# A Mamba block with routed experts: preparation four to five steps earlier, sums three steps behind the scans

## The edit

LAG goes from 2 to 3. Nearly all of the preparation moves to lower part numbers: the transposes of x from 4.5 to 0.5, the input projection from 5.5 to 1.5, the convolution from 7.5 to 4, z from 8.5 to 5.5, the projection from 9.5 to 7, dt of half 0 from 11 to 8.5 and of half 1 from 14 to 10.5, bT from 10.5 to 9.5 and behind dt of half 0, the exponential and logarithm of half 0 from 11.5 to 9. The normalisation of x moves from 2.5 of the same turn to 14 of the turn before. The Silus of conv and of z, which stood together at 8, stand at 4.5 and 5.5. The copies of y, the x1 sum (xb), the second moments and some scatters move half a step to a step later. In PE's functions (left out at the "..." of the diff) the parts take the same new numbers.

```diff
--- before.py
+++ after.py
@@ -28,7 +28,7 @@
 PAIRS = STATES // 2
 STEPS = HALVES * PAIRS
 AHEAD = 2
-LAG = 2
+LAG = 3
 H_RING = 4
 
 DECAY_SLOT = tuple(k % 3 for k in range(STEPS - 1)) + (1,)
@@ -47,17 +47,17 @@
 RING = 4
 
 RANK_PART = 4.75
-PREPARE = ([(4.5, f"xT{b}") for b in range(CH_B)]
-           + [(5.5 + h / 2, f"in{h}{b}") for h in range(HALVES) for b in range(CH_B)]
-           + [(7.5 + h / 2, f"conv{h}{b}") for h in range(HALVES) for b in range(CH_B)]
-           + [(8.5 + h / 2, f"z{h}{b}") for h in range(HALVES) for b in range(CH_B)]
-           + [(9.5, f"proj{b}") for b in range(CH_B)]
-           + [(10.5, f"bT{b}") for b in range(CH_B)]
-           + [(11 + 3 * h, f"dt{h}{b}") for h in range(HALVES) for b in range(CH_B)]
+PREPARE = ([(0.5, f"xT{b}") for b in range(CH_B)]
+           + [(1.5 + h / 2, f"in{h}{b}") for h in range(HALVES) for b in range(CH_B)]
+           + [(4 + h / 2, f"conv{h}{b}") for h in range(HALVES) for b in range(CH_B)]
+           + [(5.5 + h / 2, f"z{h}{b}") for h in range(HALVES) for b in range(CH_B)]
+           + [(7, f"proj{b}") for b in range(CH_B)]
+           + [(8.5 + 2 * h, f"dt{h}{b}") for h in range(HALVES) for b in range(CH_B)]
+           + [(9.5, f"bT{b}") for b in range(CH_B)]
            + [(15, f"du0{b}") for b in range(CH_B)])
-SCAN = [(6, f"du1{b}") for b in range(CH_B)] + [(12.5, f"yT0{b}") for b in range(CH_B)]
+SCAN = [(6.5, f"du1{b}") for b in range(CH_B)] + [(12.5, f"yT0{b}") for b in range(CH_B)]
 FINISH = ([(3.5, f"yT1{b}") for b in range(CH_B)] + [(5, f"out{b}") for b in range(CH_B)]
-          + [(6.5 + b / 2, f"xb{b}") for b in range(CH_B)]
+          + [(7.5 + b / 2, f"xb{b}") for b in range(CH_B)]
           + [(12, f"hT{b}") for b in range(CH_B)]
           + [(13.5, f"hR{b}") for b in range(CH_B)] + [(14.5, f"logit{b}") for b in range(CH_B)])
 ROUTE = [(RANK_PART, "rank0"), (RANK_PART, "rank1")]
@@ -70,7 +70,7 @@
 ROW_OF_T = BLK * RUN_OF_T
 SKEW = BLK // NEAR * (NEAR * ROW_OF_T + NEAR * RUN_OF_T)
 
-SCATTER_STEP = (5, 6, 6, 7, 7, 8, 8, 8)
+SCATTER_STEP = (5, 6, 7, 7, 8, 8, 9, 9)
 
 LAST_HC = (11, 13, 15)
 PARTS = [n / 2 for n in range(2 * STEPS)]
@@ -450,6 +450,7 @@
                     sp.dma_start(x_sb[:, :, :], x_v[(i + 2) % CHUNKS]).then_inc(s_x, 16)
                 if prepare:
                     store_c_rows(i + 1)
+                    store_diagonals(i + 1)
                 if finish:
                     rows = rows_of_chunk(f)
 
@@ -466,7 +467,6 @@
                     if not is_last(f):
                         gate_rows()
                 if prepare:
-                    store_diagonals(i + 1)
                     sp.wait_ge(s_crows, 16 * (i + 2))
                 for pair in range(PAIRS):
                     if prepare:
@@ -691,25 +691,25 @@
                     act.copy(duT[:, half, b * BLK_B:(b + 1) * BLK_B, :].rearrange("p k c -> p (k c)"), src).then_inc(s_duT, 1)
 
             def early_part(j, k):
-                if k == 9.5:
+                if k == 8:
                     inverse_std(j, mv, s_mv, s_lnv, s_rstd)
+                if k == 14:
+                    normalise(j, x_sb, x_sb, mv, shift, s_shift, s_xn)
 
             def prepare_part(j, k, banks):
-                if k == 2.5:
-                    normalise(j, x_sb, x_sb, mv, shift, s_shift, s_xn)
-                if k == 4.5:
+                if k == 0.5:
                     if not known(j, 3):
                         act.wait_ge(s_logit, 2 * (j - 2))
                     for b in range(CH_B):
                         src, at = take(banks, f"xT{b}"), bass.ds(j * CH_B + b, 1)
                         act.activation(hT[:, b * SEQ:(b + 1) * SEQ], src, ACT.Identity, scale=mod_cols[:, 1, at],
                                        bias=mod_cols[:, 0, at]).then_inc(s_hT, 1)
-                if k in (5.5, 6):
-                    half = int(2 * (k - 5.5))
+                if k in (1.5, 2):
+                    half = int(2 * (k - 1.5))
                     for b in range(CH_B):
                         src = take(banks, f"in{half}{b}")
                         act.copy(xin[:, half, b, PAD:], src).then_inc(s_xin, 1)
-                if k == 8:
+                if k == 4.5:
                     if not known(j, 2):
                         act.wait_ge(s_yg, 4 * (j - 1))
                     for half in range(HALVES):
@@ -717,19 +717,20 @@
                             src = take(banks, f"conv{half}{b}")
                             act.activation(u[:, parity(j), half, b * SEQ:(b + 1) * SEQ], src, ACT.Silu,
                                            bias=vec[:, half, TAPS:TAPS + 1]).then_inc(s_u, 1)
+                if k == 5.5:
                     for half in range(HALVES):
                         for b in range(CH_B):
                             src = take(banks, f"z{half}{b}")
                             act.activation(zs[:, parity(j), half, b * SEQ:(b + 1) * SEQ], src, ACT.Silu
                                            ).then_inc(s_zs, 1)
                     act.preload_act_table_set("natural_log_exp_and_others")
-                if k == 9.5:
+                if k == 7:
                     if not known(j, 1):
                         act.wait_ge(s_crows, 16 * j)
                     for b in range(CH_B):
                         src = take(banks, f"proj{b}")
                         act.copy(proj[:, b * SEQ:(b + 1) * SEQ], src).then_inc(s_proj, 1)
-                if k == 10.5:
+                if k == 9.5:
                     if known(j, 1):
                         act.wait_ge(s_mask, 1)
                     elif known(j, 2):
@@ -743,17 +744,17 @@
                                                   src[:, 0:BLK_B * STATES].rearrange("p (k q s) -> p q k s", q=PAIRS, s=2),
                                                   ACT.Copy, scale=near_mask[:, m:m + 1])
                         last.then_inc(s_bT, 1)
-                if k in (11, 14):
-                    half = int(k == 14)
+                if k in (8.5, 10.5):
+                    half = int(k == 10.5)
                     if not known(j, 1):
                         act.wait_ge(s_dt, 2 * j)
                     for b in range(CH_B):
                         src = take(banks, f"dt{half}{b}")
                         act.activation(v_dt[:, half, b * SEQ:(b + 1) * SEQ], src, ACT.Identity,
                                        bias=vec[:, half, TAPS + 1:TAPS + 2]).then_inc(s_v, 1)
-                if k == 11.5:
+                if k == 9:
                     log1p_exp(j, 0)
-                if k == 13.5:
+                if k == 12:
                     high_part(j, 0)
                 if k == 15:
                     copy_duT(j, 0, banks)
@@ -763,7 +764,7 @@
                     log1p_exp(j, 1)
                 if k == 3.5:
                     high_part(j, 1)
-                if k == 6:
+                if k == 6.5:
                     copy_duT(j, 1, banks)
 
             def copy_y(i, half, b):
@@ -781,8 +782,8 @@
                     for b in range(CH_B):
                         src, at = take(banks, f"out{b}"), bass.ds(f * CH_B + b, 1)
                         act.activation(gated_out[:, b, :], src, ACT.Identity, scale=mod_cols[:, 4, at]).then_inc(s_ga, 1)
-                if k in (6.5, 7):
-                    b = int(k == 7)
+                if k in (7.5, 8):
+                    b = int(k == 8)
                     src = take(banks, f"xb{b}").rearrange("p (q d) -> p q d", d=D)
                     act.copy(x1[:, b * (SEQ // P):(b + 1) * (SEQ // P), :], src).then_inc(s_x1, 1)
                 if k == 9.5:
@@ -805,12 +806,15 @@
                 act.wait_ge(s_logit, 2 * (f + 1))
                 act.activation(probs[:, :, :], probs[:, :, :], ACT.Exp).then_inc(s_exp, 1)
 
-            early_part(0, 9.5)
+            early_part(0, 8)
+            early_part(0, 14)
             for part in PARTS:
                 prepare_part(0, part, Banks(0, 0, 0, 0, [PREPARE]))
                 if part == 8:
-                    early_part(1, 9.5)
-                if part == 13.5:
+                    early_part(1, 8)
+                if part == 11:
+                    early_part(1, 14)
+                if part == 12:
                     exps(0, 0)
             for k in range(1, AHEAD):
                 exps(0, k)
@@ -824,19 +828,22 @@
                             exps(i, k)
                         elif prepare and k >= STEPS:
                             exps(i + 1, k - STEPS)
-                    if part in (1.5, 2) and finish:
-                        copy_y(i - 1, 1, int(part == 2))
+                    if part in (2.5, 3) and finish:
+                        copy_y(i - 1, 1, int(part == 3))
                     if finish:
                         finish_part(i - 1, part, banks)
                     if part == 15 and finish:
                         soften(i - 1)
+                    if prepare and part == 0.5:
+                        prepare_part(i + 1, part, banks)
                     if scan:
```

(35 more changed lines are left out.)

## The computation

```python
h = layernorm(x) * (1 + ca) + sa              # x: 16 x 512 x 128 f32
xz = bf16(h) @ in_proj_w.T
x_in, z = split(xz, 2)                        # 256 channels each
x_conv = silu(causal_depthwise_conv(x_in, conv_w, conv_b))       # 4 taps
proj = x_conv @ x_proj_w.T                    # dt_raw 64, B 16, C 16
delta = softplus(dt_raw @ dt_proj_w.T + dt_proj_b)
A = -exp(A_log)
# for every time step t, channel and state (16 states), in f32:
#   hs = exp(delta * A) * hs + delta * x_conv * B
#   y  = sum over states of hs * C
y = (y + x_conv * D_skip) * silu(z)
x = x + ga * (y @ out_proj_w.T)
h = layernorm(x) * (1 + cb) + sb
e = argmax(softmax(h @ router_w.T))           # one of 8 experts for each token
x = x + gb * (relu(h @ expert_fc[e])**2 @ expert_proj[e])
```

## The kernel as it stood

| | |
|---|---|
| time, median of 3 runs | 1079.9 us (1075.67 to 1083.47) |
| the profiled execution | 1079.97 us, span 1078.2 us |
| DVE busy | 895.0 us (83%) |
| PE busy | 748.8 us (69%), mean granted clock 0.898 |
| POOL busy | 741.6 us (69%) |
| ACT busy | 668.2 us (62%) |
| scans, L1072 | 587.6 us busy, 1201 ns each, 70.7 us idle before them, 64.6 of it behind PE's drives |
| from 400 to 500 us | PE 70.45, DVE 87.64, ACT 73.93, POOL 79.85 us busy |
| from 920 us on (expert phase) | PE 141.68, DVE 122.18, ACT 52.42, POOL 90.07 us busy of 158 |

### Its profile

The page is one execution under the profiler, slowest core; times in us unless marked ns, Lnnn a source line. Parts: engine busy times, 40 slices in busy tenths (PEclk is TensorE's granted clock), DMA queues, the critical chain, the costliest instruction groups (busy, mean ns, idle before and its releaser), DMA issues.

```text
span 1078.2 us, 21344 instructions
## 1 busy us (share of the span) xinstructions
PE 748.8 (69%) x6936; PEld 644.5 (60%) x6966; DVE 895.0 (83%) x1317; ACT 668.2 (62%) x958; POOL 741.6 (69%) x410
## 2 busy tenths in 40 slices
PE   3356767777677667767776877586767653799995
PEld 1145656566556555556665666465656542799995
DVE  2689899977987898899879888988899964588885
ACT  4575868876686767776867686779656331243431
POOL 2056799766896788778867886888689443166665
PEclk9758899988998998899879988998899895799998
DMA  2540086039414931591178117912871528454542
GB/s 65 204 110 21 4 205 156 3 66 233 104 60 71 248 90 52 128 252 34 45 171 208 41 49 163 205 57 53 183 168 52 164 81 251 106 140 128 136 132 64
DMA packets 95694, 126.73 MB, mean 118 GB/s; under 512 B 18128, under 2 KB 72736, under 8 KB 95648
## 3 DMA queue, kind: packets, MB, share of 16 engines
q1 hardware_dynamic: 88672, 108.00, 41.7%
q0 software_dynamic: 6400, 17.34, 4.6%
q10 hardware_dynamic: 576, 0.79, 0.3%
HBM read 95.10 MB, written 26.80 MB: 113 GB/s over the span
## 4 chain that ended last, share of the span: by engine, by line
PE 21%; DVE 19%; issue 14%; ACT 13%; POOL 3%; SPq 2%; DMA 2%; DVEq 1%; ACTq 1%; POOLq 0%
DVE h L1072 14%; PE y L1367 5%; ACT decay L640 5%; PE y L1454 3%; PE drive L1347 3%; PE drive L1441 3%; DMA decay<-sorted_d 1%; POOL sorted_d L557 1%; ACT h L661 1%; POOL h L585 1%; PE side L1298 1%; SPq L493 1%; PE side L1326 1%; PE side L1232 1%; ACT bT L742 1%
## 5 line engine op out<-in xcount | busy, mean ns | idle before, releaser
L585 POOL TENSOR_TENSOR h<-h,c_rep 128x1024 f32<-128x1024 f32 x250 | 581.8, 2333 | 222.4 <-DVE h L1072 218.0
L1072 DVE TENSOR_TENSOR_SCAN h<-decay,drive 128x512 f32<-128x512 f32 x512 | 587.6, 1201 | 70.7 <-PE drive L1347 64.6
L640 ACT ACTIVATE decay<-dt,a_neg 128x1024 f32<-128x1024 bf16 x256 | 278.6, 1145 | 119.9 <-DVE h L1072 119.8
L1367 PE MATMUL y<-ident_f,h 128*128 128x128 f32 x2048 | 301.0, 296 | 35.8 <-ACT y_sb L774 32.1
L1367 PEld LDWEIGHTS y<-ident_f,h 128*128 128x128 f32 x2048 | 249.2, 155 | 39.2 <-ACT y_sb L774 22.2
L1347 PE MATMUL drive<-diag,duT 128*128 128x128 bf16 x2048 | 173.9, 234 | 121.8 <-DVE h L1072 121.1
L1347 PEld LDWEIGHTS drive<-diag,duT 128*128 128x128 bf16 x2048 | 140.0, 106 | 164.1 <-DVE h L1072 119.8
L601 POOL DMA_INDIRECT out<-h2T,ids x72 | 90.1, 1251 | 67.8 <-DVE h2T L1173 51.0
L858 ACT ACTIVATE uz<-drive 128x512 f32<-128x512 f32 x72 | 43.0, 598 | 85.7 <-PE drive L1441 84.5
L1441 PE MATMUL drive<-decay,c_rep 128*128 128x128 f32 x576 | 70.0, 282 | 0.7 <-ACT decay L849 0.7
L1441 PEld LDWEIGHTS drive<-decay,c_rep 128*128 128x128 f32 x576 | 68.4, 198 | 1.1 <-ACT decay L849 1.1
(11 more groups left out here) (161 smaller groups left out, 867.9 us busy)
## 6 DMA issues: line engine op xcount, KB each, us to landing
c_rep<-c_rows_d SPq DMA_DIRECT2D x64, 512.0 KB, 12.2
diag<-diag_d SPq DMA_DIRECT2D x112, 256.0 KB, 13.1
decay<-sorted_d SPq DMA_DIRECT2D x72, 128.0 KB
decay<-sorted_d SPq DMA_DIRECT2D x72, 64.5 KB
x_sb<-x_in SPq DMA_DIRECT2D x9, 512.0 KB, 3.5
diag_d<-h SPq DMA_DIRECT2D x16, 256.0 KB, 12.0
x<-x_in SPq DMA_DIRECT2D x8, 512.0 KB, 15.9
h<-x SPq DMA_DIRECT2D x7, 512.0 KB, 4.0
```

The source lines that it names most:

```text
L585: pool.tensor_tensor(hk, hk, c_rep[:, pair, :, b * SEQ:(b + 1) * SEQ], ALU.mult).then_inc(s_hc, 1)
L640: last = act.activation(decay[:, DECAY_SLOT[k], s, :], dt[:, half, :], ACT.Exp, scale=a_neg[:, half, 2 * pair + s:2 * pair + s + 1])
L1072: last = dve.tensor_tensor_scan(h[:, k % H_RING, s, t0], decay[:, DECAY_SLOT[k], s, t0], pairs[:, :, s], 0.0, ALU.mult, ALU.add)
L1367: last = pe.matmul(y[:, b, q * P:(q + 1) * P], h[:, k % H_RING, s, t0:t0 + P], ident_f[:, :], start=first and q == 0, stop=final and q == ...
```

## Measured

New time over old: 1.0057, so slower.

The changed kernel takes 1084.57 us (median of 10 runs, 1081.8 to 1090.34), the kernel before in the same runs 1078.99 us. The ratio is 1.0057 with a 95% interval of 1.0038 to 1.0076: slower by about 0.6%, where faster by 2% was forecast. The ten runs fall into two groups, six at 1081.8 to 1084.7 us with a mean granted clock of 0.890 to 0.893 and four at 1086.6 to 1090.3 us with 0.876 to 0.879; the trace is of the first group, and its span is 2.8 us longer than that of the kernel before (1078.2 us), so about half of the 5.6 us between the medians stands in no trace here.

A forecast was written before the change was run, and what follows sets the result against it. DVE was taken to bound each turn, with its idle time to win: 1079.9 - 35 (waits) + 9 (table loads) + 3 (head) + 1 (tail) = 1058 us, range 1036 to 1082 us.

The forecast's parts named there:

- What bounds the kernel: One turn of 102.6 us is bounded by DVE, busy about 91 us; only its idle 11 to 12 us can be won.
- about half of 10.9 us: DVE's idle time behind PE's drives and l_dt: about half goes, 5 us a turn, 35 us in seven turns.
- by itself pays little: The longer lag alone gains little, since POOL doesn't hold PE's sums in the list of waits; no size given.
- the softplus of half 0: Moved, with convolution and projection, ahead of the places where PE waits for ACT; no cost of its own charged.
- The table loads and the first half: Two more ACT table loads of 1.283 us a turn, half charged: 1.3 us a turn, 9 us.
- strongest rival: Crowding only moves into the first half: 1102 us, milder about 1092; slower by over 1% got 0.10.
- The head: Before the first scan: bT behind dt and three passes, diagonals start later; 3 us given back.
- The tail: After the last scan: one more step of sums, 1 us given back.

## Afterwards

### Why the prediction was wrong

The main cause: what the change wins in waits for PE's drives it loses again in DVE's operations that POOL holds up and in new waits for the scatters to land. Over the whole trace DVE's waits for drives fell by 18.2 us (64.6 to 46.4 us) and those of log1p (the logarithm in the softplus) for ACT by 5.4 us (9.7 to 4.3 us); in return DVE's busy time rose by 10.6 us with the same 1317 instructions (log1p 22.1 to 29.8 us, the copies of the token numbers 8.0 to 13.9 us, the scans 2.8 us less), and its waits for scatters by 13.9 us (1.9 to 15.8 us). That is 23.6 us won and 24.5 us lost; with 1.9 us more of its other waits the span grew by 2.8 us.

By place in the turn (a turn scans one chunk in 16 steps): over turns 1 to 6 the steps 8, 9 and 12 to 15 got shorter by 66.0 us (264.7 to 198.7 us), the steps 4 to 7 longer by 43.9 us (138.9 to 182.8 us) and the steps 10 and 11 longer by 30.1 us (75.8 to 105.9 us); some 35 us of this is work of DVE that only changed its step. The kernel went from 1079.0 to 1084.6 us.

- **What bounds the kernel.** The forecast said DVE, with PE's late drives as the idle time to win, and that held: the scans' wait for drives fell from 64.6 to 46.4 us, 18.2 us. Forecast were 35 us of waits won, "about half of 10.9 us" in each turn, so this term came out at about half. In turn 3 the waits for drives outside steps 4 to 7 went from 7.3 us to nothing, more than forecast, but those in steps 4 to 7 rose from 2.8 to 7.3 us.
- **The lag "by itself pays little".** Undersized. The forecast gave the lag no gain of its own. With the lag of three and the later copies of y alone the kernel took 1070.45 us against 1076.89 us, 0.6% faster.
- **Missing from the sum: what DVE's moved operations meet on POOL.** This is the step that failed most plainly: the forecast moved the softplus of half 0 (log1p is its first pass on DVE) to an earlier step and put the cost of the move at nothing. In the changed kernel log1p comes right behind the scatters, where POOL works off its products without a gap, and it took 3.31 us in turns 2 to 6 (1.65 us before); with the scatters on their old steps it took 6.6 us, ending 1.09 us after POOL's row. A copy of 128x8 numbers took about 2.2 us in place of 0.17 us, behind a wait of 1.8 to 2.2 us for the scatters to land. Step 10 took 13.0 us in turns 2 to 6 and 6.9 us in turn 1, which has no scatter, so the two together cost about 6 us a turn, 30 us in five turns. With the scatters on their old steps and POOL's products of two steps cut short as well, log1p took 1.20 us, steps 10 and 11 fell from 101.9 to 75.1 us, and the kernel took 1054.6 us in place of 1082.9 us, 28 us less (27 us by the profiled spans; 8.6 us of that in turn 7, which has the same stall in the kernel before). That run leaves out a part of POOL's work, so it shows the size of the stall and not a kernel to be had, and the same cut in the kernel before wasn't run. Attempts to dodge it with all work kept failed: with log1p and the passes behind it back on their late steps the small copy took 5.4 us in its place (1085.2 us), and with the scatters a step or two earlier log1p still took 4.1 to 4.6 us (1086.1 us). In the second of these steps 10 and 11 did get 15 us shorter, but steps 12 to 15 got 18 us longer at a lower granted clock, so time won at step 10 isn't safely won; why it came back there stays open.
- **The table loads and the first half, charged with 9 us.** The forecast charged the first half of a turn with half of two more table loads of ACT, 1.3 us a turn. This is the term that was sized worst: steps 4 to 7 grew by 43.9 us in six turns. About 2.3 us a turn is the moments of x, which moved into step 7. The rest the trace puts down mostly to PE, which stands 3.6 us for DVE's gate of y ahead of the convolution (step 4, 25.4 of the 43.9 us, without a table load in the wait) and 3.4 us for ACT's Silu of z, and then works at a granted clock of 0.65 and 0.53; DVE's scans start 3.58 and 3.11 us late there. The forecast named this as its strongest rival, the crowding that only moves, and gave slower by over 1% one chance in ten. The 14 further loads came as counted, and two of them, 1.28 us each, stand in the work of ACT that PE waits for at z (step 6, 11.7 of the 43.9 us); what they cost the kernel isn't settled: with one pair less it took 1086.3 us in place of 1082.9 us, as ACT's decays of step 7 came later and steps 12 to 15 took 12.1 us more. With the convolution half a step later the first wait fell to 1.2 us, but in the profile most of it came back in the next two steps (1081.3 us, 3 us less than the change itself, in runs that spread over 12 us).
- **What didn't matter.** The head, charged with 3 us, grew by 1.4 us (the first scan at 61.05 us in place of 59.66 us), and turn 0 more than gave it back (the first scan of turn 1 at 157.23 us in place of 159.55 us). The tail, charged with 1 us for one more step of sums, didn't grow: from the end of the last scan it took 202.0 us, 204.9 us before, and 201.2 to 202.1 us in two further runs of the kernel before with other scatter steps. Late scatters alone cost nothing in the kernel before (1077.3 against 1076.9 us).

Why POOL holds DVE is argued, not shown. The Trainium skill ("SBUF — State Buffer", Who interferes with whom) says that DVE and GpSimd share a pair of SBUF ports as an exclusive lock, and that a DVE instruction with two SBUF inputs contends for it with a GpSimd instruction that reads SBUF, as does a copy in a 2-port mode. The rows agree: log1p has two inputs in SBUF, the scans read one from PSUM and ran at 1.2 us beside POOL's products. By the same section whichever starts first holds the pair for its whole instruction and the other blocks; here DVE stayed blocked through the last of three, four or five products, and the measurement decides. In which mode the copy ran no row shows.

### What to carry to other kernels

When a change moves an operation of one engine, look up in the trace what the neighbour that it conflicts with does at the new place: a DVE operation with two SBUF inputs that took 1.2 us beside an idle POOL took 3.3 to 6.6 us behind a POOL with a backlog, and a tiny copy 2 to 9 us. In a pipeline whose order is fixed, sum the change of each stretch, not only the waits that you mean to remove, and price a new wait of PE with the slower matmuls behind it (eight drives took 1.06 us behind one, 0.61 us otherwise). A part that pays by itself (here the lag, 0.6%) should be timed by itself before it is bundled.

### What the runs showed of the hardware

- A DVE operation with two SBUF inputs, and a copy of 128x8 int32, that started while POOL had products queued ended only behind the last product of the unbroken row, not behind the one then under way: log1p 1.10, 1.09 and 1.08 us after rows of 4.22 us (two), 6.30 us (three) and 10.48 us (five), the copy 0.04 us after one of 8.39 us (four). The copy took 1.9 to 5.4 us in this way in turns 2 to 6 and up to 8.75 us in turn 7 (with the early scatters), 0.16 to 0.17 us in the other cases of turns 1 to 6.
- The stall stands in the trace as busy time of the DVE operation (6.63 us for a pass of 1.20 us), not as a wait before it. The other way round, a product of POOL that started 0.16 us after log1p took 3.02 us in place of about 2.1 us.
- PE's granted clock was 0.65 in the 3.8 us behind a wait of 3.56 us and 0.53 in the 3.6 us behind one of 3.35 us, between stretches at 1.00; two matmuls of z took 1.09 us there and 0.59 us otherwise.
